# Gated cross-attention layer on eight cores: V0 in four pieces, the bias loaded over all partitions late, group 2 keys first, V2 and Q3 split by VectorE alone

## The diff under test

V0 is stored and loaded in four pieces instead of two, and three of its four parts are multiplied ahead of the turn of xn. The bias row is no longer spread by TensorE: SyncE loads it over all partitions after the last Q unit, and GpSimd scales it. In group 2 the K unit comes ahead of the Q unit in the stream, TensorE projects the keys first and has an order of its own for the group, and ScalarE and VectorE follow it. The second halves of the low parts of V2 and Q3 are made by VectorE and no longer by GpSimd.

```diff
--- before.py
+++ after.py
@@ -38,7 +38,7 @@
 
     units = [("K", 0), ("V", 0), ("Q", 0)]
     for g in range(1, LAST):
-        units += [("K", g), ("Q", g)] if g == 1 else [("Q", g), ("K", g)]
+        units += [("K", g), ("Q", g)] if g <= 2 else [("Q", g), ("K", g)]
         units += [("V", g), ("O", g - 1)]
     return units + [("L", LAST), ("Q", LAST), ("K", LAST), ("V", LAST), ("O", LAST - 1), ("F", 0)]
 
@@ -54,7 +54,7 @@
 
 def pieces(unit):
 
-    return 4 if unit in (("K", 0), *FINE) else 2 if INDEX[unit] < 12 else 1
+    return 4 if unit in (("K", 0), ("V", 0), *FINE) else 2 if INDEX[unit] < 12 else 1
 
 
 def steps(unit):
@@ -72,7 +72,7 @@
     ctx_T = given("ctx_T", [P, C, P])
     pos_bias = given("pos_bias", [G, P, HG, P])
     stream = given("weights", [len(UNITS), P * 4 * N])
-    ffn_bias = given("ffn_bias", [1, D])
+    ffn_bias = given("ffn_bias", [D])
     table_in = given("identity_mask_ln_gates_scale", [P, TABLE])
     out = nc.dram_tensor("out", [P, D], F32, kind="ExternalOutput").ap()
 
@@ -135,8 +135,6 @@
         x1_biased = sb("x1_biased", [P, D])
         unused = x1_biased
         result = h
-        bias_in = sb("bias_in", [1, D])
-        ones_row = sb("ones_row", [1, P])
         bias_row = sb("bias_row", [P, D])
         table = sb("ident_table", [P, TABLE])
         ident = table[:, 0:P]
@@ -160,7 +158,6 @@
         x_landed = sem("x_landed")
         ctx_landed = sem("ctx_landed")
         table_landed = sem("table_landed")
-        bias_spread = sem("bias_spread")
         bias_landed = sem("bias_landed")
         out_landed = sem("out_landed")
         pos_landed = [sem(f"pos_landed{s}") for s in range(2)]
@@ -242,7 +239,7 @@
             kind, g = unit
             if kind == "F":
                 return True
-            if unit in (("V", 1), ("O", 0), ("Q", 2), ("V", LAST)):
+            if unit in (("V", 1), ("O", 0), ("Q", 2), ("V", 2), ("Q", 3), ("V", LAST)):
                 return False
             if unit == ("O", LAST - 1):
                 return n == 0
@@ -297,7 +294,9 @@
                 kind, g = unit
                 if unit == ("Q", 0):
                     load_pos(0)
-                if kind == "K" and g >= 1:
+                if unit == ("Q", LAST):
+                    sp.dma_start(bias_row[:, :], ffn_bias.partition_broadcast(P)).then_inc(bias_landed, 16)
+                if unit == ("V", 2) or kind == "K" and g in (1, *range(3, G)):
                     load_pos(g)
             for half in range(2):
                 columns = slice(half * D // 2, (half + 1) * D // 2)
@@ -351,7 +350,7 @@
                 products(v_bank, ctxT, ("V", g), parts, True, True, v_done)
 
             def project_queries(g, parts=range(C)):
-                if g == 2:
+                if g == 2 and parts[0] == 0:
                     pe.wait_ge(qT_copied, 2)
                     pe.wait_ge(xT_ready, 1)
                 if g >= 3:
@@ -359,8 +358,6 @@
                 products(q_bank, xT, ("Q", g), parts, True, True, q_done)
 
             def project_out(g, parts=range(C)):
-                if g == 0:
-                    pe.wait_ge(gated_bias_ready, 1)
                 for c in parts:
                     if c % 2 == 0:
                         pe.wait_ge(attn_ready, 2 * g + c // 2 + 1)
@@ -448,15 +445,11 @@
             keep_warm(WARM_START, score_bank)
             pe.wait_ge(ctx_landed, 16)
             project_keys(0)
-            pe.wait_ge(bias_landed, 16)
-            pe.wait_ge(ones_set, 2)
-            nc.tensor.matmul(out_bank[:, :], ones_row[:, :], bias_in[:, :], start=True, stop=True).then_inc(
-                bias_spread, 1)
-            project_first_values([0, 1])
+            project_first_values([0, 1, 2])
             pe.wait_ge(table_landed, 16)
             pe.wait_ge(xn_ready, 1)
             turn(turn_bank, chunks(xn), x_turned)
-            project_first_values([2, 3])
+            project_first_values([3])
             pe.wait_ge(xT_copied, 1)
             project_turned(("Q", 0), q_bank, xT_f32, q_done)
             project_keys(1, [0, 1])
@@ -471,7 +464,18 @@
             project_values(1, [2, 3])
             project_out(0)
 
-            for g in range(2, LAST):
+            project_keys(2)
+            turn_probs(1)
+            project_queries(2, [0, 1])
+            attend(1)
+            project_queries(2, [2, 3])
+            project_values(2, [0, 1])
+            turn_queries(2)
+            project_values(2, [2, 3])
+            scores(2)
+            project_out(1)
+
+            for g in range(3, LAST):
                 project_queries(g)
                 project_keys(g, [0, 1])
                 turn_queries(g)
@@ -579,7 +583,6 @@
             act.dma_start(ctx_f32[:, :, :], ctx_T).then_inc(ctx_landed, 16)
             act.dma_start(x_sb[:, :], x_rows).then_inc(x_landed, 16)
             act.dma_start(table[:, :], table_in).then_inc(table_landed, 16)
-            act.dma_start(bias_in[:, :], ffn_bias).then_inc(bias_landed, 16)
             act.wait_ge(ones_set, 1)
             nc.scalar.activation(sqrt_dummy[:, :], ones_col[:, :], ACT.Sqrt)
             act.wait_ge(ctx_landed, 16)
@@ -593,21 +596,24 @@
             act.wait_ge(table_landed, 16)
             nc.scalar.activation(tanhs[:, :], gates, ACT.Tanh).then_inc(tanh_ready, 1)
             copy_values(0)
-            act.wait_ge(bias_spread, 1)
-            act.wait_ge(tanh_ready, 1)
-            nc.scalar.activation(bias_row[:, :], out_bank[:, :], ACT.Identity,
-                                 scale=tanhs[:, 1:2]).then_inc(gated_bias_ready, 1)
             exps(0)
             copy_keys(1)
             round_unit(("V", 1))
             round_unit(("O", 0), [0])
             attention_hi(0)
             round_unit(("O", 0), [1, 2, 3])
-            round_unit(("Q", 2))
             exps(1)
             copy_values(1)
+            round_unit(("Q", 2))
             for g in range(2, LAST):
-                if g <= LATE:
+                if g == 2:
+                    copy_keys(g)
+                    round_unit(("V", g), [0])
+                    attention_hi(g - 1)
+                    round_unit(("V", g), [1])
+                    copy_queries(g)
+                    round_unit(("O", g - 1))
+                elif g <= LATE:
                     copy_queries(g)
                     round_unit(("V", g))
                     copy_keys(g)
@@ -763,7 +769,6 @@
 
             nc.vector.memset(warm[:, :], 1.0).then_inc(warm_set, 1)
             nc.vector.memset(ones_col[:, :], 1.0).then_inc(ones_set, 1)
-            nc.vector.memset(ones_row[:, :], 1.0).then_inc(ones_set, 1)
             nc.vector.memset(masked_scores[:, :, P:P + 1], LEAST_MAX).then_inc(bound_set, 1)
             dve.wait_ge(bound_set, 1)
             dve.wait_ge(ctx_hi_ready, 1)
@@ -806,11 +811,23 @@
             vector_lo(("O", 0), 2)
             vector_lo(("O", 0), 3)
             bias_scores(1)
+            normalize_probs(1)
             vector_lo(("Q", 2), 0)
+            copy_turned_probs(1)
             vector_lo(("Q", 2), 1)
-            normalize_probs(1)
             for g in range(2, LAST):
-                if g <= LATE:
+                if g == 2:
+                    vector_lo(("V", g), 0)
+                    attention_lo(g - 1)
+                    vector_lo(("V", g), 1)
+                    copy_turned_queries(g)
+                    vector_lo(("O", g - 1), 0)
+                    vector_lo(("O", g - 1), 1)
+                    vector_lo(("Q", g + 1), 0)
+                    bias_scores(g)
+                    vector_lo(("Q", g + 1), 1)
+                    normalize_probs(g)
+                elif g <= LATE:
                     vector_lo(("V", g), 0)
                     copy_turned_probs(g - 1)
                     copy_turned_queries(g)
@@ -909,8 +926,9 @@
             mask_pos(2)
             for g in range(2, LAST):
                 if g <= LATE:
-                    pool_lo(("V", g), 1)
-                    pool_lo(("Q", g + 1), 1)
+                    if g > 2:
+                        pool_lo(("V", g), 1)
+                        pool_lo(("Q", g + 1), 1)
                 else:
                     pool_lo(("V", g), 1)
                     pool_lo(("O", g - 1), 1)
@@ -923,6 +941,9 @@
                                                     ALU.mult))
                     pool.wait_ge(x_landed, 16)
                     nc.gpsimd.tensor_tensor(base[:, :], base[:, :], x_sb[:, :], ALU.add).then_inc(base_ready, 1)
+            pool.wait_ge(bias_landed, 16)
+            nc.gpsimd.tensor_tensor(bias_row[:, :], bias_row[:, :], tanhs[:, 1:2].to_broadcast([P, D]),
+                                    ALU.mult).then_inc(gated_bias_ready, 1)
             wait_lo(pool, ("V", LAST), 1)
             pool_lo(("O", LAST - 1), 0)
             pool.wait_ge(probs_ready, LAST + 2)
@@ -958,7 +979,7 @@
         "weights": np.stack([in_pieces(unit) for unit in UNITS]),
         "pos_bias": np.ascontiguousarray(
```

(2 more changed lines are left out.)

## The program it belongs to

```python
def _L0_xattn_ref(hidden_states, key_value_states, attention_mask, position_bias, ln_weight, w_q, w_k, w_v, w_out):
    B, LQ, LK, D, H, DH = (2, 128, 128, 512, 32, 128)
    x = _rmsnorm(hidden_states, ln_weight)
    h_q = (x @ w_q.T).reshape(b, lq, H, DH)
    h_k = (key_value_states @ w_k.T).reshape(b, lk, H, DH)
    h_v = (key_value_states @ w_v.T).reshape(b, lk, H, DH)
    score = jnp.einsum('bqhd,bkhd->bhqk', h_q, h_k) + position_bias[None]
    score = jax.nn.softmax(jnp.where(m, score, -jnp.inf), axis=-1)
    score = jnp.where(m, score, 0.0)
    attn = jnp.einsum('bhqk,bkhd->bqhd', score, h_v).reshape(b, lq, H * DH)
    return hidden_states + attn @ w_out.T

def _L0_ffn_ref(x, weight, weight_scale, bias):
    w_deq = (weight * weight_scale).astype(x.dtype)
    return jnp.einsum('bsi,oi->bso', x, w_deq) + bias

x = x + jnp.tanh(g_xattn[0]) * _L0_xattn_ref(_layernorm(x), ctx_4096, mask, position_bias, ln_weight, w_q, w_k, w_v, w_out)
x = x + jnp.tanh(g_ffn[0]) * _L0_ffn_ref(_layernorm(x), weight, weight_scale, bias)
```

## The kernel as it stood

| | us |
|---|---|
| median of 3 runs | 142.24 |
| lowest and highest | 141.52 and 158.09 |
| the profiled execution | 141.07 |
| its span, slowest core (all cores) | 139.5 (138.3 to 139.5) |
| TensorE busy | 131.7 (94%) |
| weight loads of TensorE | 112.1 (80%) |
| VectorE busy | 84.8 (61%) |
| ScalarE busy | 84.8 (61%) |
| GpSimd busy | 53.4 (38%) |

### Profiler output for the unedited kernel

One profiled execution on the slowest core, in us unless ns is written; L12 is line 12 of the kernel. 1 busy time (PEld: TensorE's weight loads), 2 busy tenths in 40 slices (PEclk: granted clock), 3 DMA queues, 4 the chain that ended last, 5 costly groups with the idle time before them and its releaser, 6 DMA issues.

```text
span 139.5 us, 2833 instructions; the slowest of 8 cores (138.3 to 139.5 us)
## 1 busy us (share of the span) xinstructions
PE 131.7 (94%) x823; PEld 112.1 (80%) x823; DVE 84.8 (61%) x147; ACT 84.8 (61%) x176; POOL 53.4 (38%) x29
## 2 busy tenths in 40 slices
PE   4988999999799999999999999999999999999990
PEld 1375599988589988998899888988898889877980
DVE  1045213499937593549345849894656758995582
ACT  0412260779734956777675949664989499789310
POOL 0000033000044247242906099999391640238400
PEclk9999999999999999999999999999999999999999
DMA  2999999999999999999999999999999994000002
GB/s 69 231 288 341 298 333 334 338 331 345 321 301 288 346 333 344 324 338 355 336 341 335 349 345 352 334 326 350 357 334 314 318 315 179 7 0 0 0 2 75
DMA packets 9233, 37.76 MB, mean 271 GB/s; under 512 B 1025, under 2 KB 1409, under 8 KB 6530
## 3 DMA queue, kind: packets, MB, share of 16 engines
q1 hardware_dynamic: 8784, 36.97, 79.4%
q10 hardware_dynamic: 434, 0.61, 1.8%
HBM read 37.31 MB, written 0.26 MB: 269 GB/s over the span
## 4 chain that ended last, share of the span: by engine, by line
PE 80%; DMA 6%; ACT 5%; issue 4%; DVE 1%; SPq 1%; DVEq 1%; ACTq 0%
PE k_bank L315 19%; DMA raw<-weights 6%; PE q_bank L315 5%; PE v_bank L341 4%; PE v_bank L340 4%; PE v_bank L338 4%; PE score_bank L396 4%; PE attn_bank L406 4%; PE q_bank L338 4%; PE q_bank L340 4%; PE q_bank L341 4%; ACT w_hi L524 3%; PE out_bank L341 3%; PE out_bank L338 3%; PE out_bank L340 3%
## 5 line engine op out<-in xcount | busy, mean ns | idle before, releaser
L896 POOL TENSOR_TENSOR w_lo<-raw,w_hi 128x1024 fp32r<-128x1024 f32 x15 | 40.5, 2706 | 40.3 <-ACT w_hi L524 32.3
L669 DVE TENSOR_TENSOR w_lo<-raw,w_hi 128x1024 fp32r<-128x1024 f32 (+1 forms) x31 | 36.3, 1202 | 10.5 <-ACT w_hi L524 10.5
L524 ACT ACTIVATE w_hi<-raw 128x1024 fp32r<-128x1024 f32 (+1 forms) x46 | 42.3, 975 | 0.3 <-DMA raw<-weights 0.3
L315 PE MATMUL k_bank<-ctx_f,raw 128*128 128x128 f32 x256 | 31.7, 276 | 1.0 <-DMA raw<-weights 1.0
L315 PEld LDWEIGHTS k_bank<-ctx_f,raw 128*128 128x128 f32 x256 | 30.4, 192 | 2.3 <-issue 1.7
L902 POOL TENSOR_TENSOR masked_pos<-pos,mask_add 128x512 f32<-128x512 f32 x8 | 10.5, 1306 | 36.3 <-DMA pos<-pos_bias 36.3
L549 ACT ACTIVATE probs<-masked_scores,neg_max 128x129 f32<-128x129 f32 x32 | 12.5, 393 | 18.5 <-DVE neg_max L693 18.5
L338 PE MATMUL v_bank<-w_hi,ctxT_hi 128*128 128x512 f32 x28 | 12.1, 433 | 0.0
L338 PE MATMUL out_bank<-w_hi,attnT_hi 128*128 128x512 f32 x28 | 11.3, 405 | 0.0
L341 PE MATMUL v_bank<-w_hi,ctxT_lo 128*128 128x512 f32 x28 | 11.1, 397 | 0.0
L341 PE MATMUL out_bank<-w_hi,attnT_lo 128*128 128x512 f32 x28 | 11.1, 397 | 0.0
(11 more groups left out here) (120 smaller groups left out, 198.0 us busy)
## 6 DMA issues: line engine op xcount, KB each, us to landing
raw<-weights SPq DMA_DIRECT2D x21, 1024.0 KB, 19.6
raw<-weights SPq DMA_DIRECT2D x18, 512.0 KB, 14.8
raw<-weights SPq DMA_DIRECT2D x12, 256.0 KB, 13.6
pos<-pos_bias SPq DMA_DIRECT2D x8, 256.0 KB, 17.6
ctx_f<-ctx_T ACTq DMA_DIRECT2D x1, 256.0 KB, 5.6
x_sb<-x ACTq DMA_DIRECT2D x1, 256.0 KB, 7.2
out<-h SPq DMA_DIRECT2D x2, 128.0 KB, 1.8
ident_table<-tity_mask_ln_gates_scale ACTq DMA_DIRECT2D x1, 84.0 KB, 8.0
```

Of the source, the lines that this page charges most:

```text
L315: end = nc.tensor.matmul(bank[:, n * P:(n + 1) * P], raw[:, INDEX[unit] % RAW_SLOTS, n, c * P:(c + 1) * P], tokens[:, c, :], start=c == 0, ...
L524: nc.scalar.activation(hi, landed_f32, ACT.Copy).then_inc(hi_pieces, 1)
L669: nc.vector.tensor_tensor(lo, landed_f32, hi.bitcast(F32), ALU.subtract).then_inc(lo_vector, 1)
L896: nc.gpsimd.tensor_tensor(lo, landed_f32, hi.bitcast(F32), ALU.subtract).then_inc(lo_pool, 1)
```

## Timing with the edit

The kernel now needs 0.92% more time.

| | before | after |
|---|---|---|
| median of 22 runs each, us | 142.88 | 143.7 |
| lowest, us | 141.16 | 141.75 |
| ratio, 95% interval | | 1.0092 (1.0063 to 1.0121) |
| profiled execution, us | 141.07 | 142.79 |
| span of the slowest core, us | 139.5 | 141.3 |

Both medians hold some disturbed executions; the ratio is of the others alone. The kernel became 0.9% slower, some 1.3 us.

A forecast was written before the change was run, and what follows sets the result against it. TensorE was taken to bound the kernel, with the queue of weights full beside it. The small gains, less expected losses, were summed to 0.2 to 1.5 us off, most likely 0.8: 141.2 us, range 139.8 to 142.6 us.

The forecast's parts named there:

- The late bias load: 256 KB loaded late, with its product on GpSimd, which stood idle 8.1 us there; claimed to cost nothing.
- The multiplication of the bias: Start of TensorE's chain: dropping it frees 1.05 us; about half a microsecond was put down as lost by V1.
- the quarters of V0: First values: at some 0.8 us a quarter, their loads were claimed to keep ahead of TensorE.
- the keys of group 2 first: Group 2: the 0.90 us wait for Q2's low part goes; Q2 ready at 41.3 us, 0.65 us earlier than before.
- the first gain: V0 to V1: the earlier start from dropping the 1.05 us bias multiplication; its remainder is swallowed by the 0.65 us at Q2.
- Q3's second half: VectorE in group 2: made after the bias of the scores, about 0.5 us late, so some of the gain goes.
- The sum: Whole kernel: 0.2 to 1.5 us off, most likely 0.8 us, giving 141.2 us.

## Afterwards

### Why the prediction was wrong

It forecast 0.8 us less (141.2 us, with 139.8 to 142.6 us); the kernel became 0.9% slower, about 1.3 us.

**The late bias load was said to cost nothing. This step failed, and it is the main cause of the outcome.** With the old bias path put back into the changed kernel the ratio to the kernel before was 0.9993 (0.9955 to 1.0030) instead of 1.0092; with no bias load at all 0.9998; and the new bias path alone, in the kernel before, cost 0.6% (1.0015 to 1.0101), though it takes 1.05 us of work from TensorE. The prediction looked for the load on GpSimd, which was idle for 8.1 us and does the product for nothing. The load lies in the queue of weights instead. It is issued after the last Q unit, ahead of K, V and O weights that are wanted 20 to 30 us later, in a stream whose engines are busy all the time. Its price comes in two parts:
- The stream slows down while it is read. Every partition reads the same row of 2 KB, and over 100 to 112 us the cores moved 289 GB/s in the mean instead of 323; with this path alone in the kernel before one core was down to 105 GB/s for 2 us. With the bias read from 128 equal rows, the same 256 KB at the same place, the rate was 320 GB/s and the ratio 1.0036 (1.0007 to 1.0065), against 1.0092 (1.0063 to 1.0121). So the single row accounts for about 0.6 of the 0.9%, give or take what these intervals leave open.
- The 256 KB themselves, some 0.8 us of the stream, stand ahead of the last weights. That and all else that is left make the other 0.4% at most. Up to the scores of the last group nothing of it is seen: from the end of the output projection of group 5 to there the cores took 8.51 us before, 9.09 us with the single row, and 8.59 us with 128 equal rows, as much as with the old bias (8.60 us).

How the delay reaches the end was seen in the trace. Of the late weights it is the output weights of group 6 that matter: ScalarE stood 1.15 us for them, and in its fixed order the copy of the last keys comes behind that rounding, at 121.14 us instead of 119.22 us. TensorE waited 1.36 us, its scores of the last group began 1.9 us later (122.07 against 120.18 us), and the span ended 1.8 us later (141.3 against 139.5 us) on the slowest core. The granted clock was full on both cores over all this. The times here are those of the slowest core before and after; in the mean of the cores the scores began 0.8 us and the span ended 0.9 us later.

The HBM Reference of the Trainium skill (Specifications (TRN2)) gives about 358 GB/s as the share of a core when both of a pair run. The trace agrees in so far as the stream stands at 300 to 350 GB/s for most of the span. DMA: Bandwidth & Descriptors of the Trainium skill (Latency and other measured facts) tells of copies whose rows lie at a pitch of 4 MiB in memory and run at half the rate of a pitch of 512 KiB, and calls the clash in the memory's channels an inference. Here the pitch is zero, and the rate was 206 GB/s over 4 us on the slowest core with the engines busy (1.01), where the slowest core of before had 319 GB/s; what clashes inside the memory no run here shows.

**The multiplication of the bias was 1.05 us of TensorE, and half of it was to be kept up to the values of group 1.** Direction right, size off: less was kept. In the mean of the cores the values of group 0 begin 0.68 us earlier (12.08 against 12.76 us), their queries 0.32 us, the values of group 1 0.24 us, and the end of group 0's output projection 0.21 us. That the quarters of V0 would keep ahead of TensorE was wrong: on the slowest core it waited for weights before V0 (0.62 us) and before Q0 (0.40 us).

**With the keys of group 2 first, the queries of group 2 were to come 0.65 us earlier, what was left of the first gain included.** About right: at the end of O1, the output projection of group 1, the lead was 0.71 us, of which 0.17 us is an earlier start of the first keys. Between the ends of O0 and O1 TensorE took 15.23 us instead of 15.73 us, 0.50 us less; the wait left for Q2 was 0.31 us on the slowest core.

**Q3's second half was seen to come 0.5 us late, but only some of the gain was to go.** The wait was sized well (0.58 us) and its weight in the sum was not. The sum itself does not follow from the steps: a lead of 0.65 us that holds both gains, less some of this wait of 0.5 us, is 0.15 to 0.65 us, and not 0.8 us. Measured, nothing is left. The lead of 0.71 us at the end of O1 was -0.17 us at the end of O2, in the mean of the cores, and it stayed there to the end of O5 (-0.21 us). Two runs with the old bias path back show why. With the half moved ahead of the bias of the scores this wait was gone, but the exps and behind them ScalarE's copy of the queries came later, and TensorE stood 0.2 to 0.7 us for it, so the end of O2 did not move. With 192 KB a group taken out of the stream, so that the weights of group 3 were early, the end of O2 did not move either, because the wait for Q3 stayed. So the gain was lost inside the new orders of group 2 on ScalarE and VectorE; the landing of V3 adds a wait on some cores (for the turned probabilities, up to 0.9 us by the starts, and gone on all cores in the run with the thinner stream) and is not the reason.

A part stays open. With the old bias path the changed kernel has the cost of 1.05 us back and is as fast as before (0.9993), and without it, and without any load, it is no faster (0.9998). In their traces both come later than the kernel before to the scores of the last group (0.33 and 0.45 us, mean of the cores) and make 0.3 us up behind them, for a reason that no run shows; so without this shorter tail the rest of the change might cost some 0.2%, which the intervals (0.9955 to 1.0030, and 0.9959 to 1.0037) allow. That the first groups take the saved 1.05 us back is shown by the leads above; which of the many short waits between V0 and O2 would have to go first for the 1.05 us to reach the end was not tried.

### What to carry to other kernels

In a kernel whose transfers fill the queue, a small late load is not free: it delays every transfer behind it, so price it at the consumer with the least slack, and keep it small and early (one row of 2 KB, spread on chip, as in the kernel before) even if an engine pays a microsecond for that at a place where it waits anyway. If a row has to be loaded over all partitions, look at the GB/s of that stretch and not at the busy share, and compare with a source that has a row for each partition. And a lead on the busiest engine is worth only what the next hand-over lets through: follow it group by group before you add it to the sum.

### What the runs showed of the hardware

A load of 128 times the same 2 KB row slows all transfers that are under way beside it: 206 GB/s over 4 us on one core (319 before the change), at a busy share of 1.01. The worst 2 us of any core between 96 and 112 us had 113 GB/s after the change, 105 GB/s with the new bias path alone, 225 GB/s with the same bytes from 128 rows, and 279 GB/s before. From 100 to 112 us the mean of the cores was 289, 292, 320 and 323 GB/s in this order. From its issue to landing the load took 16.5 to 19.3 us from the single row and 16.2 to 17.9 us from 128 rows, behind the same full queue.

A second thing concerns the reading of such traces: a stall of TensorE between two accumulating products shows as 0.35 us idle and costs 0.58 us by the starts of the instructions, since the modelled end of a product lies 0.39 us behind its start while the next one starts after 0.23 us, and the first product after the stall holds the next one back for 0.31 us.
